# One gather of eight moved from GpSimd's indirect DMA to TensorE, in a graph layer on one Trainium2 core

## The chip, the cores and the metric

The kernel runs on one core of one Trainium2 chip. The core's engines work at the same time, each on its own list of instructions: TensorE (PE in the profile) multiplies matrices, VectorE (DVE) and ScalarE (ACT) work element by element, GpSimd (POOL) here issues the indexed DMAs, and SyncE (SP) issues the plain ones. They wait for each other through semaphores. PE writes to PSUM; DVE and ACT carry its results to SBUF. The metric is the device time of one execution in microseconds (us), and lower is better.

## The reference

3125 nodes have 160 features each (64 scalars and 32 vectors of 3), and there are 53125 edges. What is computed is, cut to its core:

```python
s, v = node_feature[:, :64], node_feature[:, 64:].reshape(N, 32, 3)   # node_feature = relu(layernorm(x))
skip_s, skip_v = s @ W_skip0, einsum('nmi,mk->nki', v, W_skip1)
s, v = s @ W_nl0, einsum('nmi,mk->nki', v, W_nl1)
sh1 = sqrt(3) * edge_attr / norm(edge_attr)
w0, w1, w2, w3, w4 = split(relu(edge_feature @ W_fc1) @ W_fc2)
xs, xv = s[dst], v[dst]                                               # the gather, one row of 160 per edge
tp = concat([w0 * xs, w3 * dot(xv, sh1), (w1 * xs) x sh1, w2 * xv, w4 * cross(xv, sh1)])
agg = segment_sum(tp, src) / 32
out_s, out_v = agg_s @ W_out_s + skip_s, agg_v W_out_v + skip_v
out = x + concat([silu(out_s[:, :64]), sigmoid(out_s[:, 64:]) * out_v])
```

All of it is float32.

## The kernel before

**First stage.** The nodes are normalised and projected in 25 tiles of 128 (3200 padded nodes; the node p*25+t lies on partition p, tile t). The projected rows go to `node_table` in DRAM (3200 x 160), the skip terms to the first of three tables `sums` in DRAM. The other two tables are cleared from the SBUF tile `zeros`.

**Second stage.** The edges are 416 tiles of 128. Four tiles make a group (104), two groups a block (52). Each engine runs through the groups in a loop of steps, and a step touches several groups at once, so that the engines overlap:

- **POOL** (`gathers`, L316, and `scatters`, L334). A block has 8 gathers: each is one indirect DMA that fetches 128 rows of `node_table` into one of 16 buffers `rows`. It has 8 scatters: each adds 128 finished rows into one of the three tables. POOL issues the gathers of block b+7, then the scatters of block b: 64 gathers stand ahead of the first scatter, then 8 scatters and 8 gathers alternate, and the last 7 blocks have scatters only. A scatter waits for `sums_ready` (its data), `idx_ready` (its indices) and the last scatter into the same table.
- **PE**, step g, in this order: `turn(g-1, 0)` (transposes, L421), `fc2(g)` (edge weights, L405), `outputs(g-2, 0)` (L437), `turn(g-1, 1)`, `merge(g-3, 0)` (L452), `outputs(g-2, 1)`, `turn(g-1, 2)`, in odd steps `fc1` of the next block (L387) into the PSUM tile `hid_ps`, `merge(g-3, 1)`. The first transposes and fc2 wait for `prod_ready`, that is for the products of group g-1 on DVE.
- **ACT**, step g: copies what PE leaves in PSUM, among it `msg` from `outputs` (L543), `pT` from the transposes (L534), `hid` (L526) and the finished sums (L555).
- **DVE**, step g, in this order: `cross_products(g+1)` (L680, waits for the gathers), `edge_products(g, 0)` (L706 to L709, waits for `fc2(g)`), `radial_part(g-2, 0)` (L722, waits for ACT's copy of `outputs(g-2, 0)`), `cross_sums(g+1)`, `edge_products(g, 1)`, `vectors(g-2, 0)` (L733), `same_nodes(g-2)` (L747 to L751), `radial_part(g-2, 1)`, `repeats`, `vectors(g-2, 1)`, `rows_to_add` (L772).

**Last stage.** The three tables are read back, added, gated and added to `x_sb` (L813 to L833).

## Time and profile before

| | us |
|---|---|
| time, median of 3 runs | 1436.81 (1434.0, 1436.81, 1468.65) |
| the profiled execution's own time | 1440.55 |
| its span in the trace | 1438.7 |
| POOL busy | 1081.3 (75%) |
| PE busy | 963.6 (67%) |
| DVE busy | 891.7 (62%) |
| ACT busy | 434.1 (30%) |

### The profile page before, as it was taken

To read this page: it belongs to the slowest core of one execution; us is meant where nothing else is said; L and a number is where in the kernel's file an instruction comes from. 1 tells how busy PE (TensorE), PEld (TensorE's weight loads), DVE (VectorE), ACT (ScalarE), POOL (GpSimd) and SP (SyncE) were. 2 spreads that over 40 slices of the span, in tenths; PEclk is the share of its full clock that TensorE was granted. 3 is DMA by queue.
4 is the path that set the end of the run, shared out by engine and by line. 5 is a ranking of instruction groups with operands and counts; after the bars stand their busy time and mean duration, and the time that the engine had idled before them with its cause. 6 is when DMAs were issued, how large, how long until landed. Compare 5 with 4: busy or idle time off the path is not lost.

```text
span 1438.7 us, 21679 instructions
## 1 busy us (share of the span) xinstructions
PE 963.6 (67%) x5666; PEld 801.1 (56%) x5666; DVE 891.7 (62%) x3687; ACT 434.1 (30%) x843; POOL 1081.3 (75%) x842
## 2 busy tenths in 40 slices
PE   8322786776766768767568686776866768669930
PEld 5221676664655656656466565565755656558720
DVE  7501776766655665766556576566665657659926
ACT  5100432333323223333233232323322333235420
POOL 1573788878778888878778888878878788787880
PEclk9655878787776786877768677688776867869975
DMA  9421454544534545454454454544535445456557
GB/s 335 145 73 36 74 89 91 99 81 83 92 78 76 103 78 92 88 97 79 76 92 87 78 100 79 97 84 76 102 76 96 86 77 101 76 99 95 87 53 267
DMA packets 118148, 139.45 MB, mean 97 GB/s; under 512 B 29760, under 2 KB 93760, under 8 KB 118080
## 3 DMA queue, kind: packets, MB, share of 16 engines
q0 software_dynamic: 79872, 75.03, 35.1%
q1 hardware_dynamic: 38208, 63.80, 14.2%
q14 instruction: 60, 0.49, 0.1%
q8 instruction: 8, 0.13, 0.0%
HBM read 86.10 MB, written 52.66 MB: 96 GB/s over the span
## 4 chain that ended last, share of the span: by engine, by line
PE 32%; another core or an unknown queue 22%; issue 14%; DMA 13%; POOL 10%; DVE 5%; ACT 3%; ACTq 1%; DVEq 0%; POOLq 0%; SPq 0%
PE o_ps L437 13%; DMA sums<-spare,add_idx 6%; POOL sums L334 6%; PE t_ps L421 6%; DMA sums<-to_add,add_idx 6%; PE d_ps L452 5%; PE w_ps L405 5%; POOL turn_space L316 3%; POOL rows L316 1%; ACT pT L534 1%; DVE products_space L709 1%; ACT hid L526 1%; DMA spare<-sums 1%; PE o_ps L371 0%
## 5 line engine op out<-in xcount | busy, mean ns | idle before, releaser
L437 PE MATMUL o_ps<-w,pT 128*128 128x96 f32 (+1 forms) x2496 | 390.3, 310 | 69.1 <-issue 68.6
L437 PEld LDWEIGHTS o_ps<-w,pT 128*128 128x128 f32 (+1 forms) x2496 | 366.2, 223 | 110.8 <-issue 108.7
L334 POOL DMA_INDIRECT sums<-to_add,add_idx x208 | 332.7, 1600 | 86.6 <-issue 67.8
L334 POOL DMA_INDIRECT sums<-spare,add_idx x208 | 330.5, 1589 | 71.3 <-issue 46.3
L452 PE MATMUL d_ps<-msg,same 128*128 128x192 f32 x832 | 213.1, 388 | 169.2 <-ACT spare L555 70.4
L543 ACT ACTIVATE msg<-o_ps 128x448 f32<-128x448 f32 x208 | 113.2, 544 | 629.0 <-remote 341.4
L421 PE MATMUL t_ps<-w,products_space 128*128 128x128 f32 (+1 forms) x1248 | 230.4, 312 | 91.5 <-DVE products_space L709 60.0
L452 PEld LDWEIGHTS d_ps<-msg,same 128*128 128x128 f32 x832 | 162.5, 230 | 219.2 <-issue 218.1
L722 DVE TENSOR_TENSOR radial<-msg,rhat 128x192 f32<-128x192 f32 x208 | 73.8, 355 | 334.0 <-ACT msg L543 215.5
L534 ACT ACTIVATE pT<-t_ps 128x512 f32<-128x512 f32 (+1 forms) x312 | 185.6, 595 | 183.2 <-remote 89.8
L421 PEld LDWEIGHTS t_ps<-w,products_space 128*128 128x128 f32 (+1 forms) x1248 | 173.1, 162 | 115.9 <-issue 57.0
L316 POOL DMA_INDIRECT turn_space<-node_table,to_idx x192 | 189.1, 985 | 58.5 <-issue 54.9
L405 PE MATMUL w_ps<-w,hid 64*128 64x224 f32 x832 | 139.4, 465 | 78.5 <-ACT hid L526 60.3
L316 POOL DMA_INDIRECT rows<-node_table,to_idx x112 | 111.4, 995 | 65.0 <-issue 32.0
L405 PEld LDWEIGHTS w_ps<-w,hid 64*128 64x128 f32 x832 | 91.0, 237 | 107.8 <-issue 103.8
L748 DVE SCALAR_TENSOR_TENSOR before<-from_row,from_col,w 128x128 f32<-128x128 int32 x416 | 144.3, 347 | 0.0
L316 POOL DMA_INDIRECT spare<-node_table,to_idx x112 | 111.2, 993 | 34.1 <-issue 32.9
L747 DVE TENSOR_SCALAR same<-from_row,from_col 128x128 f32<-128x128 int32 x416 | 129.8, 315 | 0.0
L680 DVE TENSOR_TENSOR products_space<-turn_space,rhat 128x256 f32<-128x256 f32 (+2 forms) x240 | 78.6, 393 | 3.1
L733 DVE TENSOR_TENSOR msg<-msg,radial 128x192 f32<-128x192 f32 x208 | 73.6, 354 | 0.1
L387 PE MATMUL hid_ps<-ef,w 128*128 128x512 f32 x104 | 70.0, 757 | 2.4 <-issue 2.2
L555 ACT ACTIVATE to_add<-d_ps 128x384 f32<-128x384 f32 x104 | 51.2, 493 | 60.2 <-remote 32.4
(86 smaller groups left out, 824.2 us busy)
## 6 DMA issues: line engine op xcount, KB each, us to landing
from_row<-nodes_row SPq DMA_DIRECT2D x52, 512.0 KB
ef<-edge_t SPq DMA_DIRECT2D x52, 256.0 KB
spare<-sums SPq DMA_DIRECT2D x9, 480.0 KB, 6.7
sums<-zeros SPq DMA_DIRECT2D x6, 672.0 KB, 8.8
sums<-to_add,add_idx POOLq DMA_INDIRECT x208
sums<-spare,add_idx POOLq DMA_INDIRECT x208
turn_space<-node_table,to_idx POOLq DMA_INDIRECT x192
sums<-spare SPq DMA_DIRECT2D x10, 240.0 KB
```

Source lines behind the costliest of these rows:

```text
L316: pool.indirect_dma_start(rows[2 * v + h][:, j, SC:CR], None, table, bass.IndirectOffsetOnAxis(ap=to_idx[:, (2 * b + h) * J + j:(2 * b + h ...
L334: pool.indirect_dma_start(sums[t], bass.IndirectOffsetOnAxis(ap=add_idx[:, 2 * v + h, j:j + 1], axis=0), to_add[2 * v + h][:, j, :], None, ...
L405: ins = nc.tensor.matmul(w_ps[m][:, q * NFC2:(q + 1) * NFC2], hid[half, par, cols], w[half, W_FC2:W_FC2 + NFC2], start=(q == 0), stop=(q = ...
L421: ins = nc.tensor.transpose(t_ps[(3 * u + c) % 2][0:ROWS[c], j * P:(j + 1) * P], prod[:, u % 2, j, a:e], ident)
L437: ins = nc.tensor.matmul(o_ps[m][:, base + oc:base + oc + n], pT[c][u % 2][:, cols], w[0:ROWS[c], wc:wc + n], start=(q == 0 and c == 0), s ...
L452: ins = nc.tensor.matmul(d_ps[:, q * M:(q + 1) * M], same[:, u % 2, 2 * m + q, :], msg[:, u % 2, 2 * m + q, 0:M], start=(q == 0), stop=(q ...
L534: nc.scalar.activation(pT[c][u % 2][:], t_ps[(3 * u + c) % 2][0:ROWS[c], :], ACT.Copy).then_inc(pT_ready, 1)
L543: nc.scalar.activation(msg[:, u % 2, 2 * m:2 * m + 2, :], o_ps[m][:, 0:2 * OUTS].rearrange("p (q o) -> p q o", q=2), ACT.Copy).then_inc(ou ...
L680: ins = nc.vector.tensor_tensor(vecs(crs[:, dst, :, i0 * V:(i0 + n) * V], n), vecs(rows[u][:, :, VE + v0 * V:VE + (v0 + n) * V], n), unit( ...
L722: nc.vector.tensor_tensor(radial[:, m].rearrange("p q (i k) -> p q i k", i=3), msg[:, u % 2, 2 * m:2 * m + 2, Q:OUTS].unsqueeze(2).broadca ...
L747: nc.vector.tensor_scalar(same[:, k, j, :], row, col, None, ALU.is_equal)
L748: nc.vector.scalar_tensor_tensor(before[:, k, j, :], row, col, lower, ALU.is_equal, ALU.mult, accum_out=key[:, 0, k, j:j + 1])
```

## The change

From block 2 on (50 of the 52), the eighth gather of each block (tile j = 3 of the odd group) is no longer issued by POOL. The `node_table` is read back once into SBUF (`table_sb`, in the place of `x_sb`, which is loaded again near the end). For each such tile:

- SP loads its 128 node numbers, broadcast to all partitions (`load_pick`, 64 KB);
- DVE compares them with the node numbers that each partition holds in its 25 tiles, in two operations, of 13 x 128 and 12 x 128 elements: `pick_nodes`. The result is 25 matrices of zeros and ones. There is one buffer for each half;
- PE multiplies each matrix with the table's tile and adds the 25 products in `hid_ps`: `pick`, 13 matmuls in an even step and 12 in the odd step after it;
- ACT copies the 160 columns into the `rows` buffer: `copy_pick`. `fc1` waits for that copy (`picked`), and so does DVE where it first reads the rows.

In PE's step g, `pick` works for block g//2 + 2. It waits for `picks_ready` to be g+1. DVE raises `picks_ready` once before its loop (half 0 of block 2) and then once at the end of each step, so that its step g brings it to g+2.

To make room, `zeros` shares its space with the products (so DVE waits for `zeroed` before the first group), and `before` has one buffer. ACT's loop is unrolled to 16 steps.

On **PE**, rows of the loop in their order. Before, in an even step, from the first transposes to the first `outputs`:

```order
L421 MATMUL t_ps<-w,products_space 96x128 [waits pT_ready]
L421 MATMUL t_ps<-w,products_space 96x128 x3
L396 REGISTER_ALU
L400 ISA [waits hid_ready]
L405 MATMUL w_ps<-w,hid 128x224 [waits prod_ready]
L405 MATMUL w_ps<-w,hid 128x224 x3
L430 REGISTER_ALU
L432 REGISTER_ALU [waits pT_ready]
L437 MATMUL o_ps<-w,pT 128x96 [waits out_copied]
L437 MATMUL o_ps<-w,pT 128x96 x5
```

The same place of an even step now (L462 is `pick`, L476 the transposes, L446 fc2, L492 outputs):

```order
L476 MATMUL t_ps<-w,products_space 96x128 [waits pT_ready]
L476 MATMUL t_ps<-w,products_space 96x128 x3
L437 REGISTER_ALU
L441 ISA [waits hid_ready]
L446 MATMUL w_ps<-w,hid 128x224 [waits prod_ready]
L446 MATMUL w_ps<-w,hid 128x224 x3
L459 ISA
L462 MATMUL hid_ps<-x_sb,picks 128x160 [waits picks_ready]
L462 MATMUL hid_ps<-x_sb,picks 128x160 x12
L485 REGISTER_ALU
L487 REGISTER_ALU [waits pT_ready]
L492 MATMUL o_ps<-w,pT 128x96 [waits out_copied]
L492 MATMUL o_ps<-w,pT 128x96 x5
```

What is new stands between fc2 and the first `outputs`, and waits for `picks_ready`.

On **DVE**, the end of a step and the beginning of the next. Before:

```order
L722 TENSOR_TENSOR radial<-msg,rhat 128x192 [waits msg_ready,out_copied]
L759 SCALAR_TENSOR_TENSOR key<-key 128x4 [waits same_ready]
L733 TENSOR_TENSOR msg<-msg,radial 128x2x96 [waits radial_ready]
L772 TENSOR_TENSOR add_idx<-key,from_col 128x4 [waits added2,added0,added1,repeats_ready]
L680 TENSOR_TENSOR products_space<-turn_space,rhat 128x4x64 [waits crossed,gathered14]
L680 TENSOR_TENSOR products_space<-turn_space,rhat 128x4x32 x2
L680 TENSOR_TENSOR products_space<-turn_space,rhat 128x4x64
L680 TENSOR_TENSOR products_space<-turn_space,rhat 128x384
L706 TENSOR_TENSOR products_space<-w_ps,turn_space 128x2x96 [waits prod_turned,crossed,fc2_done]
```

The same place now (L855 is `pick_nodes`, L792 the radial part, L803 vectors, L842 the indices, L750 the cross products):

```order
L792 TENSOR_TENSOR radial<-msg,rhat 128x192 [waits msg_ready,out_copied]
L829 SCALAR_TENSOR_TENSOR key<-key 128x4 [waits same_ready]
L803 TENSOR_TENSOR msg<-msg,radial 128x2x96 [waits radial_ready]
L842 TENSOR_TENSOR add_idx<-key,from_col 128x4 [waits added0,added1,added2,repeats_ready]
L855 TENSOR_TENSOR picks<-pick_row,w 128x1664 [waits picks_read,pick_in1]
L750 TENSOR_TENSOR products_space<-turn_space,rhat 128x4x64 [waits crossed,picked,gathered15]
L750 TENSOR_TENSOR products_space<-turn_space,rhat 128x4x32 x2
L750 TENSOR_TENSOR products_space<-turn_space,rhat 128x4x64
L750 TENSOR_TENSOR products_space<-turn_space,rhat 128x384
L776 TENSOR_TENSOR products_space<-w_ps,turn_space 128x2x96 [waits prod_turned,crossed,fc2_done]
```

The new operation stands behind the last one of the step, ahead of the next step's cross products.

```diff
+FIRST_PICK = 2
+PICKS = BLOCKS - FIRST_PICK
+PICK_J = J - 1
+PICK_HALVES = ((0, 13), (13, NT))
...
+def rows_landed(u, i):
+    if u % 2 == 0:
+        return 16 * J * (i + 1)
+    return 16 * (J - 1) * (i + 1) + (16 if u // 2 < FIRST_PICK else 0)
...
+            def load_pick(n, par):
+                if not valid(n, BLOCKS):
+                    return
+                if valid(n - FIRST_PICK - 2, PICKS):
+                    sp.wait_ge(picks_ready, 2 * (n - FIRST_PICK) - 2)
+                sp.dma_start(pick_row[:, par, :],
+                             nodes_pick[:, bass.ds(n * P, P)].partition_broadcast(P)).then_inc(pick_in[par], 16)
...
+            sp.wait_ge(table_out, 16 * STEPS)
+            sp.dma_start(table_sb[:], table_d).then_inc(table_back, 16)
             for b in range(LOOP):
                 load_from(b + 1, (b + 1) % 2)
                 load_features(b + 2, b % 2)
+                load_pick(b + 4, b % 2)
...
+            sp.wait_ge(picks_read, 2 * PICKS)
+            sp.dma_start(x_sb[:], x_d).then_inc(x_back, 16)
...
                     for j in range(J):
+                        if b >= FIRST_PICK and h == 1 and j == PICK_J:
+                            continue
                         pool.indirect_dma_start(
...
                 if valid(b - 1, BLOCKS):
                     pe.wait_ge(hid_ready, b)
+                    pe.wait_ge(picked, min(b, PICKS) if isinstance(b, int) else b)
...
+            def pick(n, half):
+                if not valid(n, BLOCKS):
+                    return
+                m = n - FIRST_PICK
+                if isinstance(m, int) and m == 0 and half == 0:
+                    pe.wait_ge(table_back, 16)
+                pe.wait_ge(picks_ready, 2 * m + half + 1)
+                a, e = PICK_HALVES[half]
+                for t in range(a, e):
+                    ins = nc.tensor.matmul(hid_ps[:, 0:F], picks[half][:, t - a, :], table_sb[:, t, :],
+                                           start=(t == 0), stop=(t == NT - 1), skip_group_check=True)
+                ins.then_inc(picks_read, 1)
...
                 turn(g - 1, u1, 0)
                 fc2(g, u, 2 * i + u // 2)
+                if valid(g, GROUPS):
+                    pick(2 * i + u // 2 + FIRST_PICK, u % 2)
                 outputs(g - 2, u2, 0)
...
+            def copy_pick(n, u):
+                if not valid(n, BLOCKS):
+                    return
+                act.wait_ge(picks_read, 2 * (n - FIRST_PICK) + 2)
+                if valid(2 * n + 1 - ROWS_RING, GROUPS):
+                    act.wait_ge(prod_ready, 2 * (2 * n + 1 - ROWS_RING) + 2)
+                nc.scalar.activation(rows[u][:, PICK_J, SC:CR], hid_ps[:, 0:F], ACT.Copy).then_inc(picked, 1)
...
                 copy_turned(g - 1, u1, 0)
+                if u % 2 == 1 and valid(g, GROUPS):
+                    copy_pick(b + FIRST_PICK, (u + 2 * FIRST_PICK) % ROWS_RING)
                 copy_outputs(g - 2, u2, 0)
...
-                dve.wait_ge(gathered[u], 16 * J * (i + 1))
+                dve.wait_ge(gathered[u], rows_landed(u, i))
+                if u % 2 == 1 and not (isinstance(g, int) and g < 2 * FIRST_PICK):
+                    dve.wait_ge(picked, b + 1 - FIRST_PICK)
...
+            def pick_nodes(n, half, par, k=1):
+                if not valid(n, BLOCKS):
+                    return
+                m = n - FIRST_PICK
+                if half == 0:
+                    dve.wait_ge(pick_in[par], 16 * k)
+                if valid(m - 1, PICKS):
+                    dve.wait_ge(picks_read, 2 * m + half - 1)
+                a, e = PICK_HALVES[half]
+                nc.vector.tensor_tensor(
+                    picks[half][:, 0:e - a, :],
+                    pick_row[:, par, :].unsqueeze(1).broadcast_to([P, e - a, P]),
+                    w[:, W_NODE + a:W_NODE + e].unsqueeze(2).broadcast_to([P, e - a, P]),
+                    ALU.is_equal).then_inc(picks_ready, 1)
...
                 if not early:
                     rows_to_add(g - 2, u2, 2 * LOOP * i + (u - 2) // 2)
+                if u % 2 == 0:
+                    pick_nodes(2 * LOOP * i + u // 2 + FIRST_PICK, 1, u // 2 % 2)
+                else:
+                    pick_nodes(2 * LOOP * i + u // 2 + 1 + FIRST_PICK, 0, (u // 2 + 1) % 2,
+                               LOOP * i + (u // 2 + 1) // 2 + 1)
...
+            pick_nodes(FIRST_PICK, 0, 0)
+            dve.wait_ge(zeroed, 16 * (2 * len(ZERO_RUNS) + 1))
```

## Rows read from the trace of the kernel before

**Rows 1.** The page: busy time of each engine, and the granted clock in 40 slices.
```profile
PE 963.6 (67%) x5666; PEld 801.1 (56%) x5666; DVE 891.7 (62%) x3687; ACT 434.1 (30%) x843; POOL 1081.3 (75%) x842
...
PEclk9655878787776786877768677688776867869975
```

**Rows 2.** Groups by shape on POOL, 200 to 1300 us: busy, mean ns, idle before.
```profile
L334 POOL DMA_INDIRECT sums<-spare,add_idx x175 | 278.3, 1590 | 59.9 <-issue 40.5 <-DMA sums<-spare,add_idx 18.8 <-ACT to_add L555 0.3
L334 POOL DMA_INDIRECT sums<-to_add,add_idx x170 | 272.0, 1600 | 55.5 <-issue 41.5 <-DMA sums<-to_add,add_idx 12.7 <-ACT to_add L555 0.7
L316 POOL DMA_INDIRECT turn_space<-node_table,to_idx x160 | 158.5, 991 | 48.8 <-issue 45.1 <-DVE products_space L709 2.1 <-DMA sums<-spare,add_idx 0.6
```

**Rows 3.** Two stretches: length, busy us (instructions) per engine, clock, DMA share, GB/s.
```profile
700.00:800.00 100.00, 68.72 (x408) 58.67 (x408) 61.81 (x260) 28.69 (x55) 79.47 (x62) 0.79 0.48 85
1300.00:1370.00 70.00, 63.83 (x490) 56.01 (x489) 68.72 (x300) 35.90 (x69) 56.95 (x37) 1.00 0.62 93
```

**Rows 4.** Timeline near the end, full clock: start, us, instructions, [idle before <-releaser].
```profile
1322.84 1.58 PE L437 MATMUL o_ps<-w,pT 96*128 96x96 f32 x12
...
1324.53 0.55 ACT L543 ACTIVATE msg<-o_ps 128x448 f32<-128x448 f32 x1 [1.87 <-PE o_ps L437]
...
1324.69 0.82 PE L452 MATMUL d_ps<-msg,same 128*128 128x192 f32 x4
...
1325.34 1.48 PE L437 MATMUL o_ps<-w,pT 96*128 96x96 f32 x12
...
1326.90 0.35 DVE L722 TENSOR_TENSOR radial<-msg,rhat 128x192 f32<-128x192 f32 x1
...
1329.12 0.35 DVE L733 TENSOR_TENSOR msg<-msg,radial 128x192 f32<-128x192 f32 x1
...
1332.47 1.63 DVE L680 TENSOR_TENSOR products_space<-spare,rhat 128x256 f32<-128x256 f32 x5
```

**Rows 5.** Timeline of DVE after the last group: two sizes of one operation.
```profile
1411.52 1.16 DVE L813 TENSOR_TENSOR spare<-spare 128x960 f32<-128x960 f32 x1 [33.23 <-DMA spare<-sums]
...
1418.76 0.49 DVE L829 TENSOR_TENSOR x_sb<-x_sb,spare 128x320 f32<-128x320 f32 x1
```

**Rows 6.** Timeline of all engines in the middle, 704 to 729 us.
```profile
704.96 1.02 POOL L316 DMA_INDIRECT turn_space<-node_table,to_idx  x1 [0.30 <-DVE products_space L709]
...
707.27 1.58 PE L437 MATMUL o_ps<-w,pT 96*128 96x96 f32 x12
...
713.73 0.55 ACT L543 ACTIVATE msg<-o_ps 128x448 f32<-128x448 f32 x1 [6.63 <-remote]
...
715.39 1.62 POOL L334 DMA_INDIRECT sums<-spare,add_idx  x1 [0.30 <-issue]
...
720.15 1.62 PE L452 MATMUL d_ps<-msg,same 128*128 128x192 f32 x4 [7.36 <-ACT spare L555]
...
725.10 2.87 PE L437 MATMUL o_ps<-w,pT 96*128 96x96 f32 x12
...
728.09 0.54 ACT L543 ACTIVATE msg<-o_ps 128x448 f32<-128x448 f32 x1 [4.06 <-PE o_ps L437]
...
728.76 0.36 DVE L722 TENSOR_TENSOR radial<-msg,rhat 128x192 f32<-128x192 f32 x1 [2.38 <-ACT msg L543]
```

**Rows 7.** Timeline of POOL: first gather, first scatter, last gather, last scatter.
```profile
44.56 1.15 POOL L316 DMA_INDIRECT rows<-node_table,to_idx  x1 [31.12 <-DMA node_table<-spare]
...
145.48 1.62 POOL L334 DMA_INDIRECT sums<-to_add,add_idx  x1 [19.03 <-issue]
...
1279.56 0.94 POOL L316 DMA_INDIRECT spare<-node_table,to_idx  x1 [0.30 <-issue]
...
1402.38 1.55 POOL L334 DMA_INDIRECT sums<-spare,add_idx  x1 [0.30 <-issue]
```

**Rows 8.** Timeline of ACT while the first 64 gathers are issued.
```profile
86.40 0.59 ACT L534 ACTIVATE pT<-t_ps 96x512 f32<-96x512 f32 x1 [7.12 <-issue]
134.00 0.54 ACT L543 ACTIVATE msg<-o_ps 128x448 f32<-128x448 f32 x1 [47.01 <-remote]
```

More of the change, by code:

```diff
@@ L63 @@
 W_DUMP = W_LT + P
-W_END = W_DUMP + 1
+W_NODE = W_DUMP + 1
+W_END = W_NODE + NT
 NFC2 = 2 * S + 3 * V
@@ L189, in build_program @@
             sem(n) for n in ("out_done", "out_copied", "radial_ready", "msg_ready"))
+        table_back, x_back = sem("table_back"), sem("x_back")
+        pick_in = [sem(f"pick_in{k}") for k in range(2)]
+        picks_ready, picks_read, picked = sem("picks_ready"), sem("picks_read"), sem("picked")
         same_ready, repeats_ready, idx_ready = sem("same_ready"), sem("repeats_ready"), sem("idx_ready")
@@ L569, in step @@
                 if u % 2 == 1:
-                    hidden(LOOP * i + u // 2 + 1, (u // 2 + 1) % 2)
+                    hidden(b + 1, (u // 2 + 1) % 2)
                 collect(g - 3, u3, 1, b3)
             hidden(0, 0)
-            for u in range(RING + SKEW):
+            for u in range(ROWS_RING + SKEW):
                 step(0, u)
-            with act.Fori(1, GROUPS // RING - 1) as i:
-                for u in range(SKEW, RING + SKEW):
+            with act.Fori(1, GROUPS // ROWS_RING) as i:
+                for u in range(SKEW, ROWS_RING + SKEW):
                     step(i, u)
-            for u in range(SKEW, RING + TAIL - 1):
-                step(GROUPS // RING - 1, u)
+            for u in range(SKEW, GROUPS % ROWS_RING + TAIL - 1):
+                step(GROUPS // ROWS_RING, u)
             for c, tt in enumerate(LAST):
```

36 lines of the change are left out of this document (24 added, 12 removed).

## The prediction

> **What bounds the kernel now.** I read the busy times first: POOL leads with 1081.3 us, and PE, DVE and ACT lie well below it [rows 1]. Then POOL's own groups between 200 and 1300 us. A scatter takes 1.60 us with 0.33 us before it (115.4 us over 345), a gather 0.99 with 0.30, and nearly all of these pauses are its own issue [rows 2]. A block is 8 of each: 8 x 1.93 + 8 x 1.29 = 25.8 us. POOL starts its gathers at 44.6 us and ends its scatters at 1402.4 [rows 7], and in between it waits for nobody but for 19.0 us at the first scatter. So a gather less per block looks like 1.29 us less.
>
> The next question is what the other engines have to spare. Near the end, where POOL has only scatters, the clock is 1.00, DVE is busy 68.7 of 70 us, and PE runs 490 matmul records [rows 3]. The code has 53 records in a step (12 transposes, 8 of fc2, 24 of the outputs, 8 of the merges, 1 of fc1), so that is 9.2 steps, 7.6 us each: 15.2 us for a block of two, with DVE full. In the middle the same work has 25.8 us. But there it is disturbed twice in each block:
>
> - While gathers are issued (704.96 to 715.39 us, the first scatter), PE's results come late. The outputs that PE started at 707.27 take 1.6 us by the profile, and ACT gets them at 713.73, after a wait of 6.6 us for "remote"; PE then stands still for 7.4 us until 720.15 [rows 6]. At the start, under 64 gathers in a row, ACT waits 47.0 us in the same way, until 134.0 [rows 8].
> - PE then works at half clock: the 12 records of the outputs take 2.87 us instead of 1.58 [rows 4, 6]. The granted clock over 700 to 800 us is 0.79 [rows 3], so 42% of a block, 10.7 us, are at the 1.2 GHz level.
>
> **The change, part by part.**
>
> *POOL* issues 50 gathers less, 50 x 1.29 = 64 us. Six of them (blocks 2 to 7) stand ahead of the first scatter, which waits 19.0 us for others anyway. If POOL stayed the bound, 44 x 1.29 = 57 us would be won.
>
> *PE* gets 25 matmuls of 160 columns per block. The nearest rows: two matmuls of 192 columns start 0.65 us ahead of what follows (1324.69 to 1325.34), 0.325 us each, and six of 96 columns took 1.48 to 1.58 us, 0.25 each [rows 4]. By columns (160/192 of 0.325) one costs 0.27 us (bounds 0.25 and 0.325): 13 are 3.5 us, 12 are 3.25, mean 3.4 us per step. At half clock 6.8.
>
> *DVE* gets two operations of 1664 and 1536 elements. 960 elements took 1.16 us and 320 took 0.49 [rows 5], 1.05 ns per element, which gives 1.90 and 1.76, mean 1.83 us per step (bounds 1.6, if the broadcast inputs read faster, and 2.0, by proportion). DVE's work per step is then 7.6 + 1.8 = 9.4 us, PE's about 6.8 + 3.4 = 10.2 us. Both fit into half of a 24.5 us block. By sums alone the change would win.
>
> *The order is what decides.* PE's step g picks before `outputs(g-2, 0)` and waits for `picks_ready` of g+1, which DVE raises at the end of its step g-1. DVE in step g waits in `radial_part(g-2, 0)` for ACT's copy of just those outputs, and builds the next matrices only at the step's end. That closes a ring through one step:
>
> 1. DVE from its radial part (1326.90) to the start of the next step's cross products (1332.47): 5.57 us [rows 4].
> 2. DVE builds the matrices: 1.83 us.
> 3. PE picks: 3.4 us.
> 4. PE's outputs from their start (1322.84) to ACT's copy (1324.53): 1.69 us, and from ACT's start to DVE's radial part (728.09 to 728.76) 0.67 us [rows 4, 6].
>
> Sum 13.2 us per step, 26.4 per block, at full clock and undisturbed: already more than POOL's 24.5. In the kernel before, the ring had no such link: PE's outputs hung on DVE's products in the middle of its step. At half clock link 3 is 6.8 and link 4 is 2.99 + 0.67 [rows 6], so the ring is 17.9.
>
> *Disturbances.* 10.7 us at half clock per block cost 10.7 x (1 - 13.2/17.9) = 2.8 us. (If PE's own work of 20.4 us is what counts there, 3.8.) The gathers' stall of 7.4 us, now with 7 of 8 gathers, is 6.5 us. In the ring 7.4 of 13.2 us are DVE's and can go on meanwhile, so between 0.44 x 6.5 = 2.9 and all 6.5 us are lost. I take the lower values, since PE has more work and fewer long gaps than before: 26.4 + 2.8 + 3.3 = **32.5 us per block**, with 26.4 and 37 as ends.
>
> *What I cost at nothing.* The reading back of the table (2 MB): the first products on DVE are not there before the first gathers have landed, and POOL has over 70 us of gathers to issue. The 50 broadcasts of 64 KB stand on SP behind the loads of a block, and are asked for two blocks before DVE needs them. ACT's 50 copies of 160 columns are under 0.5 us each on an engine that is busy 30%, and they run while PE does the outputs. DVE's wait for `zeroed`: those transfers are older than the table. The reloading of x: SP waits for the last pick, which is four steps and the whole tail from its use; without that cover it is one transfer of 2 MB, some 10 us.
>
> **The sum.** First scatter: the gathers ahead are 6 less (7.6 us), so PE's results come free at about 134.0 - 7.6 = 126; the first sums need two more steps, now with picks, and some backlog: 155 us (145.5 before). From there steps 3 to 99 have picks. 85 of them lie beside gathers: 42.5 blocks x 32.5 = 1381. 12 lie beside scatters only: 12 x 13.2 = 158. Six without picks: 6 x 7.6 = 46. From the last sums to the end: 1440.55 - 1402.4 = 38, and 4 us for the last scatters. Sum 155 + 1381 + 158 + 46 + 42 = **1782 us**, against the profiled 1440.55; the median of the runs is 0.3% lower, which I do not correct for. Each us per block is 42.5 us.
>
> **Rivals.**
>
> - *The ring, but hardly disturbed.* PE gets busier and its clock may stay up; the matrices are built while gathers run. With 26.4 to 30 us per block: 1523 to 1676 us. For it: at the end of the kernel PE holds 1.00 at gaps of a us or so. Against it: the 7.4 us of standstill per block [rows 6]. This is also what a rule of the Trainium skill gives (page "SBUF — State Buffer", section "Who interferes with whom"): only DVE and GpSimd share ports, and PE and ACT never wait on anyone. By it no gather would hold PE up and a block would be 26.4 us plus clock, 29.2 at most. The rows of PE and ACT during gathers do not look like that, so it gets less.
> - *Worse: the picks crawl.* 26 records more stand in PE's queue when the gathers start, and each is held up as the outputs are now. Then the whole 6.5 us and the 3.8 are lost, and more: 36.7 to 41 us per block, 1960 to 2140 us. For it: the 47 us at the start, where the stall grew with what PE had to do [rows 8].
> - *Faster: POOL stays the bound.* If the ring closes under 12.2 us per step (half of POOL's 24.5), its 44 gathers come off the path: 1440.6 - 57 = 1384 us. It would take links 2 and 3 together at 4.2 us or less instead of 5.2, and a stall hidden wholly in POOL's scatters. The kernel before does hide its stall so, with 15.2 us of work in 25.8; the new ring has no such room.
> - *Both limits about equal:* a ring of 12.7 to 13 us, undisturbed, 1415 to 1465 us.
>
> **Chances.** The forecast (blocks of 30 to 36 us, 1676 to 1930) 0.60; hardly disturbed 0.18; worse 0.12; faster 0.06; equal 0.04. I draw the range from 1570 to 1940: it leaves out the two fast cases (0.10), a third of the little disturbed one and part of the worst. Two per cent of 1437 is 29 us, about what a measurement of this kernel tells from no change: faster 0.06, same 0.04, slower 0.90.
>
> **What would show it.** In the changed kernel's trace POOL should no longer be near full in the middle: it should wait before scatters for ACT's sums, and its busy time fall by 50 x 0.99 = 50 us. PE's first pick of a step should wait for DVE's matrices in nearly every step, and DVE's radial part for ACT's `msg`. The distance from one step's radial part to the next should be 13 us where no gathers run. The pick's matmuls should start 0.27 us apart, and the new DVE operations take 1.8 us. Should POOL be found full and DVE not waiting for `msg`, the ring is wrong and the kernel faster; should the steps beside scatters alone be far from 13 us, a link is mis-sized; should blocks in the middle be near 27 us, the disturbances are.

## The result, and the profile after

The changed kernel takes **1723.8 us** in the median of 10 runs (1702.7 to 1739.5), the kernel before 1445.0 in its 10 runs beside them (1434.0 to 1470.5): a ratio of 1.193, 95% interval 1.187 to 1.200. Some executions of either kernel are up to 2.5% longer than its fastest, and the ratios and intervals here leave those over 1.5% out. The forecast was 1782 us, with 1570 to 1940 as its range. The execution in the trace took 1727.86 us, its span is 1726.1.

The page of the changed kernel, against [rows 1]: busy time of each engine, and the granted clock in 40 slices.

```profile
PE 1276.5 (74%) x8166; PEld 1151.8 (67%) x8166; DVE 1061.5 (61%) x3787; ACT 434.3 (25%) x893; POOL 1079.8 (63%) x792
...
PEclk9758887888989898998888888898888888888885
```

No engine is near full. POOL issues 50 instructions fewer, and its busy time is the same as before. Its groups between 200 and 1300 us show why, against [rows 2]:

```profile
L374 POOL DMA_INDIRECT sums<-spare,add_idx x144 | 244.2, 1696 | 138.0 <-issue 98.5 <-ACT spare L621 31.7 <-DMA sums<-spare,add_idx 7.9
L374 POOL DMA_INDIRECT sums<-to_add,add_idx x141 | 244.2, 1732 | 156.0 <-issue 113.1 <-ACT to_add L621 39.3 <-DMA sums<-to_add,add_idx 3.6
L356 POOL DMA_INDIRECT turn_space<-node_table,to_idx x119 | 117.5, 987 | 36.3 <-issue 34.1 <-DMA sums<-spare,add_idx 1.5 <-DMA sums<-to_add,add_idx 0.6
```

A gather costs what it did. 285 scatters now have 294.0 us of idle time before them, where 345 had 115.4, so POOL is waiting for finished sums. A scatter also takes 1.71 us instead of 1.60; over 416 scatters that is 47 us, nearly the 50 that the missing gathers saved. The same stretches as in [rows 3], the second one moved to where the changed kernel has scatters only:

```profile
700.00:800.00 100.00, 80.41 (x546) 73.55 (x546) 66.83 (x243) 26.61 (x55) 68.13 (x50) 0.91 0.45 80
1500.00:1600.00 100.00, 80.47 (x489) 73.91 (x487) 63.38 (x232) 26.74 (x54) 47.52 (x29) 0.83 0.34 53
```

Beside scatters alone DVE is busy 63%, not 98%: the steps there are no longer set by its work. What they are set by stands in the waits between 200 and 1300 us (waiting group <- released by: us in total, times, longest):

```profile
DVE radial L792 <- ACT msg L600: 261.9, 73, 6.5
...
PE hid_ps L462 <- DVE turn_space L855: 109.0, 35, 3.2
...
PE hid_ps L462 <- DVE picks L855: 17.0, 16, 2.0
```

DVE's radial part waits for ACT's `msg`, PE's picks wait for DVE's matrices: the two ends of the ring. One turn of it, near the end, from the timeline (start, us, instruction, [idle before <-releaser]):

```profile
1568.46 1.91 DVE L855 TENSOR_TENSOR picks<-pick_row,w 128x1664 f32<-128x1664 int32 x1
...
1570.42 5.47 PE L462 MATMUL hid_ps<-x_sb,picks 128*128 128x160 f32 x26 [2.47 <-DVE picks L855]
...
1575.73 1.48 PE L492 MATMUL o_ps<-w,pT 96*128 96x96 f32 x12
...
1577.32 0.55 ACT L600 ACTIVATE msg<-o_ps 128x448 f32<-128x448 f32 x1 [9.59 <-PE o_ps L492]
...
1577.99 0.36 DVE L792 TENSOR_TENSOR radial<-msg,rhat 128x192 f32<-128x192 f32 x1 [5.03 <-ACT msg L600]
...
1583.36 1.75 DVE L855 TENSOR_TENSOR turn_space<-pick_row,w 128x1536 f32<-128x1536 int32 x1
...
1585.17 6.44 PE L462 MATMUL hid_ps<-x_sb,turn_space 128*128 128x160 f32 x24 [3.07 <-DVE turn_space L855]
```

Each row starts within 0.16 us of the end of the one before it, save between 1577.99 and 1583.36, which is DVE's own work. From build to build it is 14.9 us. One thing is not as in the sum: the 26 records of the picks take 5.47 us, and 24 take 6.44. In the middle of the kernel some are faster:

```profile
700.47 3.80 PE L462 MATMUL hid_ps<-x_sb,picks 128*128 128x160 f32 x26 [0.95 <-DVE picks L855]
...
711.84 1.74 DVE L855 TENSOR_TENSOR turn_space<-pick_row,w 128x1536 f32<-128x1536 int32 x1
...
713.59 1.76 POOL L374 DMA_INDIRECT sums<-spare,add_idx  x1 [0.30 <-issue]
...
713.64 5.20 PE L462 MATMUL hid_ps<-x_sb,turn_space 128*128 128x160 f32 x24 [3.18 <-DVE turn_space L855]
```

PE stood idle 0.95 us before the fast picks, and 2.5 to 3.2 us before the slow ones. The records of a matmul are 0.136 us apart in the one (0.27 us per matmul) and 0.27 in the slowest, twice as long, with a granted clock of 0.52 over those picks: that is nearly all at the 1.2 GHz level. The idle time just before the picks is not the whole rule, though. Between 300 and 1200 us all 29 picks of 12 matrices stood behind 2.8 to 3.2 us of it, and 26 were slowed. Of the 30 of 13 matrices, 14 stood behind 0.9 to 2.0 us and none was slowed; the 16 behind 0.16 us or less all were, with one or two longer waits of PE (up to 7.0 us) in the 9 us before them. From first scatter to first scatter, 44 successive blocks beside gathers take 30.97 us each in the mean (27.1 to 36.6), and the four beside scatters only 30.75.

### The profile page after: what moved, and what is told of

Same layout as the page of the kernel before. It is cut to its first block, busy times and chain, and to the rows that moved or that the text cites. A ratio compares the mean times of both kernels' runs of the same rounds, so it can differ in the third digit from the quotient of the medians.

```text
span 1726.1 us, 27069 instructions
## 1 busy us (share of the span) xinstructions
PE 1276.5 (74%) x8166; PEld 1151.8 (67%) x8166; DVE 1061.5 (61%) x3787; ACT 434.3 (25%) x893; POOL 1079.8 (63%) x792
## 3 DMA queue, kind: packets, MB, share of 16 engines
q1 hardware_dynamic: 45696, 71.19, 12.5%
## 4 chain that ended last, share of the span: by engine, by line
PE 36%; issue 18%; DVE 15%; DMA 12%; another core or an unknown queue 11%; ACT 4%; POOL 2%; DVEq 1%; ACTq 0%; POOLq 0%; SPq 0%
PE hid_ps L462 22%; PE o_ps L492 6%; DMA sums<-spare,add_idx 6%; DMA sums<-to_add,add_idx 5%; DVE turn_space L855 4%; DVE picks L855 3%; PE t_ps L476 3%; PE w_ps L446 2%; ACT pT L591 2%; PE d_ps L507 2%; POOL sums L374 1%; ACT msg L600 1%; DVE products_space L750 1%; DVE before L818 1%
## 5 line engine op out<-in xcount | busy, mean ns | idle before, releaser
L374 POOL DMA_INDIRECT sums<-to_add,add_idx x208 | 360.8, 1734 | 257.7 <-issue 183.6
L792 DVE TENSOR_TENSOR radial<-msg,rhat 128x192 f32<-128x192 f32 x208 | 74.3, 357 | 584.0 <-ACT msg L600 414.9
L462 PE MATMUL hid_ps<-x_sb,turn_space 128*128 128x160 f32 x1200 | 269.6, 406 | 149.4 <-DVE turn_space L855 149.4
L462 PEld LDWEIGHTS hid_ps<-x_sb,turn_space 128*128 128x128 f32 x1200 | 257.5, 277 | 167.2 <-DVE turn_space L855 166.7
L492 PE MATMUL o_ps<-w,pT 128*128 128x96 f32 (+1 forms) x2496 | 311.1, 273 | 29.3 <-issue 29.3
L492 PEld LDWEIGHTS o_ps<-w,pT 128*128 128x128 f32 (+1 forms) x2496 | 305.6, 192 | 31.5 <-issue 30.1
L462 PEld LDWEIGHTS hid_ps<-x_sb,picks 128*128 128x128 f32 x1300 | 224.2, 230 | 60.2 <-DVE picks L855 47.3
L462 PE MATMUL hid_ps<-x_sb,picks 128*128 128x160 f32 x1300 | 236.2, 350 | 36.1 <-DVE picks L855 26.4
L507 PE MATMUL d_ps<-msg,same 128*128 128x192 f32 x832 | 172.1, 329 | 59.1 <-ACT spare L621 33.7
L476 PE MATMUL t_ps<-w,products_space 128*128 128x128 f32 (+1 forms) x1248 | 191.7, 276 | 14.2 <-DVE products_space L779 8.8
L446 PE MATMUL w_ps<-w,hid 64*128 64x224 f32 x832 | 131.8, 444 | 94.5 <-ACT hid L583 87.2
L507 PEld LDWEIGHTS d_ps<-msg,same 128*128 128x128 f32 x832 | 131.7, 190 | 93.3 <-issue 85.2
L446 PEld LDWEIGHTS w_ps<-w,hid 64*128 64x128 f32 x832 | 86.2, 224 | 119.7 <-issue 109.6
L476 PEld LDWEIGHTS t_ps<-w,products_space 128*128 128x128 f32 (+1 forms) x1248 | 146.5, 142 | 22.7 <-DVE products_space L779 9.9
```

Source lines behind the costliest of these rows:

```text
L374: pool.indirect_dma_start(sums[t], bass.IndirectOffsetOnAxis(ap=add_idx[:, 2 * v + h, j:j + 1], axis=0), to_add[2 * v + h][:, j, :], None, ...
L446: ins = nc.tensor.matmul(w_ps[m][:, q * NFC2:(q + 1) * NFC2], hid[half, par, cols], w[half, W_FC2:W_FC2 + NFC2], start=(q == 0), stop=(q = ...
L462: ins = nc.tensor.matmul(hid_ps[:, 0:F], picks[half][:, t - a, :], table_sb[:, t, :], start=(t == 0), stop=(t == NT - 1), skip_group_check ...
L476: ins = nc.tensor.transpose(t_ps[(3 * u + c) % 2][0:ROWS[c], j * P:(j + 1) * P], prod[:, u % 2, j, a:e], ident)
L492: ins = nc.tensor.matmul(o_ps[m][:, base + oc:base + oc + n], pT[c][u % 2][:, cols], w[0:ROWS[c], wc:wc + n], start=(q == 0 and c == 0), s ...
L507: ins = nc.tensor.matmul(d_ps[:, q * M:(q + 1) * M], same[:, u % 2, 2 * m + q, :], msg[:, u % 2, 2 * m + q, 0:M], start=(q == 0), stop=(q ...
```

## The experiments

All ran beside the kernel before on the same chip; its median was 1434 to 1436 us. The changed kernel was not run again beside them. The kernel before took 1445.0 us beside it and 1434 to 1436 here, so sessions can differ by some 10 us.

### Is it the ring, or the work?

**The gain alone.** The kernel before, without the eighth gather of the odd groups from block 8 on, and nothing in its place (so these rows hold old data).

```diff
+                        if b >= ROWS_LOOP and h == 1 and j == J - 1:
+                            continue
```

> The kernel before, with 44 gathers less (the eighth of each block from block 8 on is left out, its rows are those of an earlier block, so part of the computation is missing) and nothing in their place. It measures what the change could win at all. If POOL alone sets the pace of the middle, as its lack of pauses says: 44 x 1.29 = 57 us less, 1380 to 1390 us. If the other engines are in truth level with POOL there (15.2 us of work and about 10 us of standstill per block of 25.8), little is won: 1415 to 1440 us, and POOL would show pauses before its scatters.

Measured: 1390.2 us, ratio 0.964 (0.950 to 0.978). The block is 24.5 us. The 44 gathers are worth what the profile priced them at, in a kernel where POOL is the bound.

**The ring cut on DVE.** Matrices built before the radial part, so that they no longer hang on `msg`:

```diff
                 edge_products(g, now, 0)
+                if u % 2 == 0:
+                    pick_nodes(2 * LOOP * i + u // 2 + FIRST_PICK, 1, u // 2 % 2)
+                else:
+                    pick_nodes(2 * LOOP * i + u // 2 + 1 + FIRST_PICK, 0, (u // 2 + 1) % 2,
+                               LOOP * i + (u // 2 + 1) // 2 + 1)
                 radial_part(g - 2, u2, 0)
...
                     rows_to_add(g - 2, u2, 2 * LOOP * i + (u - 2) // 2)
-                if u % 2 == 0:
...
```

> The changed kernel with the same work, but DVE builds its matrices ahead of radial_part(g-2, 0) instead of at the end of its step. Theory of the order (the ring): the build then no longer hangs on PE's outputs of the same step, DVE fills a wait with it, and the rest (transposes and fc2 1.4, picks 3.6, outputs and copy 2.3, radial part to the last products 2.2 us) is 9.5 us per step at full clock, below POOL's 12.2: 1390 to 1480 us, and PE waits for the matrices hardly ever. Theory of the work (PE's 10.2 us and DVE's 9.4 us per step at a mixed clock are too much, wherever they stand): 1650 to 1730 us, as changed. If only the gathers' standstill counts: no change either.

Measured: 1454.9 us, 1.010 (1.002 to 1.019).

**The ring cut on PE.** The picks behind the outputs, at the end of the step's transposes (and ACT's copy behind its third one):

```diff
                 fc2(g, u, 2 * i + u // 2)
-                if valid(g, GROUPS):
-                    pick(2 * i + u // 2 + FIRST_PICK, u % 2)
                 outputs(g - 2, u2, 0)
...
                 turn(g - 1, u1, 2)
+                if valid(g, GROUPS):
+                    pick(2 * i + u // 2 + FIRST_PICK, u % 2)
```

> The changed kernel with the same work, but PE picks behind turn(g-1, 2), ahead of fc1, and ACT copies behind the third transposes. Theory of the order: the first outputs no longer stand behind the picks, so the ring is cut at its other link; PE has 10.2 us of work per step, plus a short wait for ACT's copy ahead of fc1: 1400 to 1500 us. Theory of the work: 1650 to 1730 us.

Measured: 1480.4 us, 1.029 (1.020 to 1.039).

**Both cuts.**

> Both moves together. Theory of the order: no ring and PE free of waits for DVE, so as good as the better of the two or better: POOL's bound is 1384 us (44 gathers less), expected 1385 to 1470. Theory of the work: 1650 to 1730 us.

Measured: 1458.0 us, 1.015 (1.010 to 1.019).

Each cut alone, with all the work of the change kept, takes away 240 to 270 of the 280 us; both together take away no more. So it is the ring that costs these, and not the work. In the kernel that builds early POOL is the bound again: in its trace between 300 and 1200 us nearly all its idle time is its own issue.

**The ring kept, its third link cut short.** PE multiplies with 1 or 2 of the 13 or 12 matrices (the picked rows are then incomplete).

```diff
-                for t in range(a, e):
+                for t in (a, e - 1) if half else (a,):
```

> The changed kernel as it is, matrices built at the end of DVE's step and waited for by PE, but PE multiplies with one or two of the 13 or 12 matrices only (so the picked rows are incomplete): the third link of the ring shrinks from 3.4 (half clock 6) to 0.3-0.5 us and all others stay. Theory of the ring: 13.2 - 3.1 = about 10 us per step undisturbed, less than half of POOL's 24.5, so POOL is the bound again, 1385-1460 us. Rival, not the length of the ring counts but that PE waits for DVE at all at this place (or that DVE has the builds): blocks stay at 30-31 us, 1650-1730 us.

Measured in a single execution: 1483.6 us. POOL has no wait of its own left and is busy 747 of 900 us, so the limit moved to it, as expected. The size was missed by 24 us: its scatters take 1.75 us and its gathers 1.20. 36 of the scatters start while DVE builds matrices and take 2.82 us, 223 others 1.58; what that is follows below.

### Where do the two disturbances come from?

**PE kept busy.** The changed kernel with eight matmuls more (16 records) ahead of PE's wait, into columns that nothing reads:

```diff
+                for _ in range(8):
+                    nc.tensor.matmul(hid_ps[:, 2 * P:2 * P + F], ident, w[:, 0:F], start=False, stop=False,
+                                     skip_group_check=True)
                 pe.wait_ge(picks_ready, 2 * m + half + 1)
```

> The changed kernel as it is, with the ring, and eight more matmuls of 160 columns on PE ahead of its wait for the matrices, into columns that nothing reads. They take 8 x 0.27 = 2.2 us at full clock where PE stood still 2.5 to 3.5 us. Clock theory (the steps beside scatters take 15.3 us instead of 13.2 because PE stands still before every pick and then picks at half clock, 5.5 to 6.4 us instead of 3.6): with the gap filled the picks take 3.6-4.0 us, the steps beside scatters 13.2-13.7 us, blocks in the middle 27-29.5 us, time 1560-1660 us, granted clock above 0.93. Rival, the slow picks come from something else (the matrices or the table are read late): picks stay at 5.5 us, the time stays at 1724 us. Second rival, the added work falls on the ring (at half clock 8 x 0.54 = 4.3 us are longer than the gap): 1725-1800 us.

Measured: 1814.5 us, 1.266 (1.259 to 1.273). The time is a miss: it lies above even what the second rival gave, the added work on the ring. The picks themselves did what the clock theory said. All are now fast: from their first record to the outputs it is 3.36 us (12 matmuls) and 3.54 (13), where the changed kernel has 3.4 to 6.4. From one radial part to the next the even steps take 12.9 us, and the steps beside scatters 12.8 to 13.4. But the odd steps in the middle take **20.9 us**. In each, the row of gathers falls, ACT gets PE's results late, and PE waits for ACT in turn (300 to 1200 us, then one such step; L460 are the extra matmuls):

```profile
PE w_ps L446 <- ACT hid L586: 161.7, 25, 6.8
...
744.86 0.54 ACT L603 ACTIVATE msg<-o_ps 128x448 f32<-128x448 f32 x1 [8.16 <-remote]
...
746.46 1.89 DVE L858 TENSOR_TENSOR picks<-pick_row,w 128x1664 f32<-128x1664 int32 x1
...
746.51 1.86 PE L446 MATMUL w_ps<-w,hid 64*128 64x224 f32 x8 [6.82 <-ACT hid L586]
...
748.31 4.63 PE L460 MATMUL hid_ps<-w 128*128 128x160 f32 x16
...
752.73 3.84 PE L465 MATMUL hid_ps<-x_sb,picks 128*128 128x160 f32 x26
```

Such a step is 20.9 - 13.3 = 7.6 us longer than one beside scatters, and two parts make it up. From the radial part to the build it is 9.6 us instead of 5.4: 4.1 us are the late results. From the end of the build to the first pick it is 3.6 us instead of 0.1: the matrices are ready, but the extra matmuls stand ahead of the picks and, behind the wait of 6.8 us, take 3.4 us in the mean instead of 2.4. So 3.5 us belong to the edit itself, and the standstill under gathers costs 4.1 us per block here.

**Gathers one by one.** First without the ring: the kernel that builds early, with one gather ahead of each scatter instead of seven in a row.

```diff
+                        if mixed:
+                            one_gather(b + AHEAD, (b + AHEAD) % ROWS_LOOP, h, j)
                         if j % 2 == 0:
                             pool.wait_ge(sums_ready, 4 * b + 2 * h + 1 + j // 2)
...
-                if b + AHEAD < BLOCKS:
+                mixed = 0 < b and b + AHEAD < BLOCKS
+                if b == 0:
                     gathers(b + AHEAD, (b + AHEAD) % ROWS_LOOP)
-                scatters(b, b % LOOP)
+                scatters(b, b % LOOP, mixed)
```

> The ring is cut as before, and POOL issues its gathers of a block one by one between the scatters (scatter, gather, scatter, ...) instead of eight scatters and then seven gathers. Theory of the burst: PE's results come late only while gathers stand in a row, so the idle time of ACT and PE put down to remote releases falls by more than half and PE's granted clock stays up; POOL is the bound, so the time moves little, 1425-1465 us. Rival, each single gather holds PE's results up for its own time: the same total of late results, spread evenly, the same clock of 0.90 and the same time of 1455 us. Second rival, the mixed order takes POOL's issue pauses up (a gather after a scatter costs more than one after a gather) or makes scatters wait for sums one block earlier: 1480-1540 us.

Measured: 1514.6 us, 1.057 (1.051 to 1.062). Between 300 and 1200 us no wait of ACT or DVE is put down to "remote" any more; with the gathers in a row ACT alone had 171 us of them. POOL is the bound and got slower, 27.5 us per block. It now meets the builds more often: 54 of its scatters start inside one and take 2.97 us (see below), the others 1.59.

The same edit in the kernel before:

> The kernel before, with nothing changed but the place of the gathers on POOL: one before each scatter from the second block on, eight of each per block. Theory, gathers in a row make PE's results come late and the idle time then makes PE fall to half clock: the waits of ACT put down to remote releases (356 us between 300 and 1200 us) fall to near zero, the granted clock rises from 0.76 to above 0.9. POOL is the bound in both, so the time follows its instructions: 8 x (1.60 + 0.33) + 8 x (1.10 + 0.31) = 26.7 us per block against 25.8, 1450-1490 us. Rival, the late results belong to each gather and not to the row: remote waits and clock as before, 1430-1450 us.

Measured: 1494.0 us, 1.039 (1.033 to 1.046). Half of the theory holds, and the block is 27.0 us where its sum gave 26.7. The kernel before, ACT between 300 and 1200 us:

```profile
ACT msg L543 <- remote: 248.0, 52, 11.7
...
ACT pT L534 <- remote: 58.9, 27, 3.7
```

With the mixed queue both are gone. But PE's clock is 0.76 as before, since PE now waits for DVE instead, and DVE for its index buffers, which POOL frees too slowly:

```profile
PE t_ps L433 <- DVE products_space L721: 250.6, 63, 7.0
...
DVE add_idx L784 <- DMA sums<-spare,add_idx: 180.5, 33, 5.6
```

So the standstill belongs to gathers in a row, and the low clock does not hang on the standstill: PE's other waits bring it about as well.

POOL's instructions are longer here, too: a scatter takes 1.68 us and a gather 1.10, against 1.60 and 0.99. Most of that is DVE again, without any build. 66 scatters start inside the subtraction of L702, which reads two SBUF tiles, and take 1.98 us; all 201 others take 1.57.

```profile
715.30 0.55 DVE L702 TENSOR_TENSOR spare<-products_space 128x384 f32<-128x384 f32 x1
715.31 1.98 POOL L345 DMA_INDIRECT sums<-to_add,add_idx  x1 [0.30 <-issue]
```

**Both at once.** The changed kernel, ring and all, with the extra matmuls and the mixed queue (the two diffs above).

> The kernel with the ring and eight extra matmuls ahead of PE's wait (1814.5 us; picks at full clock, 3.4 to 3.6 us, but blocks of 34.2 us in the middle against 29.0 by its links beside scatters only), now with POOL's gathers one by one between the scatters. Theory, what the extra matmuls lost in the middle is the gathers' standstill, since PE no longer has an idle gap to make up for it: without the bursts every step is as beside scatters, 14.5 us or 29.0 per block, 1580-1640 us, and the ring alone still keeps it above 1500. Rival, the extra matmuls themselves are the cost (they lie on the ring also without a standstill): 33 to 34 us per block, 1770-1820 us.

Measured: 1495.8 us, 1.047 (1.039 to 1.055), below what was expected. This is the ring all but undisturbed. Its timeline:

```profile
710.76 0.36 DVE L809 TENSOR_TENSOR radial<-msg,rhat 128x192 f32<-128x192 f32 x1 [3.14 <-ACT msg L617]
...
716.28 1.89 DVE L872 TENSOR_TENSOR picks<-pick_row,w 128x1664 f32<-128x1664 int32 x1
...
718.23 3.56 PEld L479 LDWEIGHTS hid_ps<-x_sb,picks 128*128 128x128 f32 x26 [0.37 <-DVE picks L872]
...
721.86 1.48 PE L509 MATMUL o_ps<-w,pT 96*128 96x96 f32 x12
...
723.46 0.55 ACT L617 ACTIVATE msg<-o_ps 128x448 f32<-128x448 f32 x1 [7.95 <-issue]
...
724.12 0.36 DVE L809 TENSOR_TENSOR radial<-msg,rhat 128x192 f32<-128x192 f32 x1 [3.41 <-issue]
```

From radial part to radial part it is 13.36 us here, and 13.06 in the mean of 74 steps. Between 300 and 1200 us:

```profile
300.00:1200.00 900.00, 872.30 (x6481) 805.06 (x6480) 669.74 (x2412) 275.48 (x551) 729.63 (x517) 1.00 0.49 86
```

PE keeps the full clock throughout. POOL is nearly full here as well: it waits only 23 us for ACT's sums, so a somewhat shorter ring would not have been much faster. The 14.5 us that I expected came from link sums near the end that took in a step beside the last gathers; the steps beside scatters alone had 12.8 to 13.4 already.

### Why are POOL's instructions slower?

With the ring cut, POOL is the bound, and yet the kernel that builds early takes 1455 us and not 1390. Two rows in its timeline:

```profile
1022.50 0.95 POOL L356 DMA_INDIRECT rows<-node_table,to_idx  x1 [0.30 <-issue]
1023.49 1.75 DVE L855 TENSOR_TENSOR turn_space<-pick_row,w 128x1536 f32<-128x1536 int32 x1
1023.75 2.31 POOL L356 DMA_INDIRECT rows<-node_table,to_idx  x1 [0.30 <-issue]
```

The second gather starts 0.26 us into the build and ends 0.82 us after the build's end. That holds for all of them (300 to 1200 us, the kernel that builds early):

| POOL's instruction | gathers | mean us | scatters | mean us |
|---|---|---|---|---|
| starts while a build runs | 31 | 1.95 | 41 | 2.47 |
| a build starts while it runs | 15 | 0.97 | 45 | 1.61 |
| neither | 192 | 1.00 | 191 | 1.59 |

From the end of the build it is 0.82 us (gather) and 1.43 us (scatter) to the end of the instruction, in the median. An instruction that has begun isn't touched, nor is the build: 78 builds start while an indirect DMA is being issued, and they take 1.75 and 1.88 us like the other 22. Two edits of `pick_nodes`, both on the kernel that builds early.

**Short operations**, the same two wide inputs:

```diff
+                for c in range(a, e, 3):
+                    n3 = min(3, e - c)
+                    ins = nc.vector.tensor_tensor(
+                        picks[half][:, c - a:c - a + n3, :],
...
```

> The ring is cut as in the run with the matrices built early (1454.9 us, POOL full, block 26.3 us), and each operation that builds matrices (1664 or 1536 elements, 1.75 to 1.9 us) is cut into five or four of 384 elements (about 0.45 to 0.55 us each by the rows of similar size), the same work and the same two inputs. Theory A, POOL is held up when one long operation of DVE overlaps its instruction: POOL's means go back from 1.725 and 1.10-1.135 us to about 1.60 and 0.99, the block to 24.8 us, the time to 1390-1415 us. Theory B, every microsecond of a build that overlaps POOL costs it the same, however it is cut: means stay at 1.7 and 1.1, time 1445-1465 us. Theory C, the slowdown of POOL is not from the builds but from the ring's other edits (fewer pauses of other engines): also 1445-1465 us, with stretched POOL instructions that overlap no build.

Measured: 1475.5 us in the median of 6 (1440.7 to 1493.1), 1.028 (1.022 to 1.034, of all six). The kernel that builds early had 1453.7 to 1457.2, so one of the six is 13 us better and five are worse; whether there is a gain isn't decided. The trace is of the shortest of the six. In it an instruction that starts inside a build takes 1.40 us (37 gathers) and 1.99 (44 scatters), shorter than with long builds, but not 1.00 and 1.60. Why the other executions are longer stays open.

**One wide input**, each tile's matrix by its own comparison with one number per partition:

```diff
+                for c in range(a, e):
+                    ins = nc.vector.tensor_scalar(picks[half][:, c - a, :], pick_row[:, par, :],
+                                                  w[:, W_NODE + c:W_NODE + c + 1], None, ALU.is_equal)
```

> The ring is cut as before, and each build is 13 or 12 operations of 128 elements that compare the one row of numbers with one number per partition instead of a second operand as wide as the output. DVE's work for the matrices grows by about 0.7 us per step (25 instead of 2 fixed costs per block), which has room. Theory A (only long operations hold POOL up) and theory A2 (only a wide second input does): POOL's means 1.60 and 0.99, 1390-1415 us. Theory B (any DVE work on this data holds POOL up in proportion): means stay at 1.7 and 1.1 or rise, 1445-1490 us. Together with the run of short operations: if that one stays at 1455 and this falls to 1400, it is the second input; if both fall, the length is enough.

Measured: 1464.5 us, 1.025 (1.018 to 1.032), and scatters are no longer held: 46 that start inside a build take 1.58 us, 189 others 1.60 (gathers 1.09 in 59 and 1.01 in 186).

```profile
L374 POOL DMA_INDIRECT sums<-to_add,add_idx x142 | 226.3, 1594 | 64.4 <-issue 37.1 <-ACT to_add L621 23.4 <-DMA sums<-to_add,add_idx 3.9
```

This edit took away the second wide input, but it also made the operations shorter, 128 elements instead of 384. Other operations of nearly one length tell the two apart. The subtraction of 0.55 us with two SBUF inputs (L702 above) holds 66 scatters to 1.98 us; in the trace of the version that follows, 48 scatters start inside the reduction of 0.58 us behind it, which has one input, and take 1.57. From the end of that subtraction to the end of the scatter it is 1.45 us, as behind a long build (1.43). So it is the second input. The time did not follow: POOL now waits 42 us for ACT's sums, and the rows of gathers still hold PE up (DVE waits 115.5 us for "remote" at its products).

### The version that follows

Three edits together: build early, one wide input, mixed queue.

> Three edits together: the matrices built early (ring cut), each tile's matrix built by its own operation against one number per partition, and POOL's gathers issued one by one between the scatters. In the run with the mixed queue alone no wait of ACT was left to remote releases, but the scatters that overlapped a build took 2.67 us (70 of 263 between 300 and 1200 us), the others 1.59; in the run with one-input builds a scatter took 1.59 whether it overlapped a build or not, but POOL waited 42 us there for sums held up by the gathers. Theory: both costs are gone together. Block = 8 x (1.59 + 0.31) + 7 x (1.10 + 0.31) = 25.1 us, 45 blocks after a start at about 133 us, and 90 us for the rest: 1350-1410 us, below the kernel before. Rival: DVE (10.1 us of work per step) or PE (10.2) becomes the bound, POOL waits for sums: 1430-1470 us. Second rival: POOL is slowed by something else than wide second inputs in the mixed order (the gathers that follow scatters, as 1.10 instead of 1.00 us hints): scatters above 1.75 us, 1470-1515 us.

Measured: **1401.1 us**, 0.978 (0.974 to 0.983): faster than the kernel before, and 323 us faster than the changed one. Its page and its POOL groups between 300 and 1200 us:

```profile
PE 1148.6 (82%) x8166; PEld 1025.9 (73%) x8166; DVE 1131.8 (81%) x4937; ACT 450.1 (32%) x893; POOL 1060.6 (76%) x792
...
PEclk9776999999999999999999999999999999988655
```

```profile
L387 POOL DMA_INDIRECT sums<-spare,add_idx x146 | 233.5, 1599 | 44.5 <-issue 42.7 <-ACT spare L635 1.8
...
L367 POOL DMA_INDIRECT turn_space<-node_table,to_idx x126 | 134.0, 1063 | 38.4 <-issue 32.9 <-DMA sums<-spare,add_idx 2.7 <-DMA sums<-to_add,add_idx 2.4
```

A block is 24.92 us, and the rows give 8 x (1.60 + 0.31) + 7 x (1.07 + 0.31) = 24.9. With the first two edits alone it is 1464 us, with the first and the third 1515, so neither of the last two gains without the other (the second and third without the first weren't run).

## Why the prediction was right, point by point

**The bound before, and the gain.** Right: 24.5 us per block without the gathers, 44 x 1.29 = 57 us forecast, 45 us measured in the medians and 59 in the traced executions (1440.55 to 1381.91).

**The ring.** Right, shown by two different cuts, and its links by the run with a busy PE and the mixed queue. Means over the middle, for turns of the ring with 12 matrices and with 13:

| link | forecast | changed kernel | busy PE, mixed queue |
|---|---|---|---|
| 1 radial part to build | 5.57 | 5.45, 7.37 | 5.37, 5.44 |
| 2 build | 1.83 | 1.75, 1.89 | 1.75, 1.89 |
| 3 picks (to the outputs) | 3.4 | 5.30, 4.50 | 3.36, 3.62 |
| 4 outputs to radial part | 2.36 | 2.43, 2.25 | 2.27, 2.26 |
| end of build to first pick | 0 | 0.06, 0.17 | 0.06, 0.07 |
| sum | 13.2 | 15.0, 16.2 | 12.8, 13.3 |

**The clock.** In the middle, 2.8 us per block forecast; link 3 is longer by (4.50 - 3.62) + (5.30 - 3.36) = 2.8. That the two agree is partly luck. The forecast took over 10.7 us at half clock from the kernel before and let them slow link 4 too, to 3.66 us. The granted clock between 300 and 1200 us is 0.87, so it is about 8 us, link 4 stays at 2.3 to 2.4, and the picks bear nearly all of it. (The other price given, 3.8 us, doesn't follow from the terms beside it; only the upper end and the worst rival use it.) Beside scatters only, this term failed: the prediction put full clock there, because [rows 3] show 1.00. The ring itself leaves PE idle 2.4 to 3.2 us in each step there, and the picks come right behind that gap. 15.4 us per step instead of 13.2; filling the gap brought the fast picks back.

**The gathers' standstill.** 3.3 us per block forecast, between 2.9 and 6.5. What is left in the middle is 30.97 - 26.1 - 2.8 = 2.1 us, outside the bounds, and with PE kept busy 4.1, inside them. The bounds took the standstill as a fixed 6.5 us, of which the ring hides a fixed part. What it costs is not fixed. That PE's slack before the picks takes up part of it would fit both numbers, but no run shows that. The rule that the prediction weighed (the Trainium skill, "SBUF — State Buffer", "Who interferes with whom": PE and ACT never wait on anyone) would make it nothing. The traces do not agree: the same gathers in a row cause remote waits, and set apart they cause none. What in a row of gathers holds PE's results up isn't shown by any run.

**The sum.** First scatter 140.1 instead of 155; 42.5 blocks x 30.97 = 1316 instead of 1381; 12 steps x 15.4 = 185 instead of 158; the rest, by difference, 87 instead of 88. That is 1728 instead of 1782. The forecast was 54 us high: 65 from the block (the standstill and a ring of 13.05 instead of 13.2), 15 from the start, less 27 from the clock beside scatters. So misses of 80 us one way and 27 the other partly cancel.

**The signs.** PE's wait for the matrices (51 in some 71 steps), DVE's for `msg`, POOL's for the sums, 0.27 us per matmul at full clock, builds of 1.75 and 1.89: all there. POOL's busy time did not fall by 50 us, as was said. Scatters that start inside a build gave it back (51 of 2.15 us, the 182 others 1.58), which the prediction didn't see; in the ring it costs little, as POOL has time there.

**The rivals.** "Hardly disturbed" (26.4 to 30) is what the ring does without gathers in a row and without gaps, 26.1. "POOL stays the bound" needed a ring under 12.2 us, and no step of the undisturbed ring was under 12.5. "Both limits about equal" was priced wrongly: a ring of 12.7 to 13 us put into the prediction's own sum gives 1475 to 1504 us, not 1415 to 1465, and a ring of 13.05 measured 1496. The point that no rival held: with the order put right, the work of the change doesn't give 1384 but 1455, since it slows the engine that it was to relieve.

## What to carry to other kernels

When work moves from a full engine to others with room, draw the waits of one step as a loop and add up its links before counting busy time: here the place of one operation was worth 270 us, and the work itself 65 (1455 against 1390). Look up the granted clock behind TensorE's waits and price its next work by it: with 2.4 to 3.2 us of idle time in each step of 15, the picks took up to twice their time. Then look at what the new work does to the engine that it relieves: beside POOL's indirect DMAs, DVE's operations want at most one wide SBUF input. Only with that did it pay here to take the gathers out of their row: by itself the mixed queue cost 4% in the kernel before and in the one that builds early.

## What the runs showed of the hardware

- **DVE with two wide SBUF inputs holds POOL at the start of an indirect DMA.** What is left of the operation when the DMA instruction starts is waited out: the scatter ends 1.43 us after it, the gather 0.82. A running instruction isn't held. Operations of other lines with two SBUF inputs do it for their own length: 1.98 us instead of 1.57 for 66 scatters that start inside a subtraction of 0.55 us. In the kernel before, a scatter takes 1.67 us where it starts inside a cross product of L680 (34 of them), 1.57 inside `edge_products` of L706 to L709, which read one input from PSUM. The Trainium skill ("SBUF — State Buffer", "Who interferes with whom") has tensor_tensor with two SBUF inputs contend with GpSimd's reads, which agrees, and infers that descriptor generation is not stalled by it, which does not: 2.47 us instead of 1.59 for 41 scatters.
- **Gathers in a row make PE's results late, and the same gathers between scatters don't.** Remote waits of ACT between 300 and 1200 us: 356 us in the kernel before, none with the mixed queue. A gather behind a scatter is hardly longer by itself: with DVE idle it takes 1.01 us, against 0.95 in a row. Most of the rest of its mean of 1.10 us comes from DVE's two-input operations.
- **The standstill has no fixed price**: 2.1 us per block in the changed kernel and 4.1 in the same kernel with some 2.4 us of matmuls more per step.
